# Linear-attention block in fp32: all engines' batch loops written out, and VectorE's work at the batch junction put in another order

### What is the reference?

```python
# x: (16, 256, 80, 80) fp32, 8 heads of 32 channels, N = 6400 tokens
xn = group_norm(x, G=32, eps=1e-5)               # no scale, no shift
xt = xn.reshape(b, c, -1).transpose(0, 2, 1)     # (16, 6400, 256)
q, k, v = split(xt @ qkv_w.T + qkv_b, 3)
q = relu(q);  k = relu(k + pos_enc)              # then to heads: (16*8, 6400, 32)
z = 1.0 / (einsum('bic,bc->bi', q, k.sum(axis=1)) + 1e-06)
kv = einsum('bjc,bjd->bcd', k, v)
out = einsum('bic,bcd,bi->bid', q, kv, z)
out = out @ proj_w.T + proj_b
y = x + from_tokens(out)
```

### Which lines change?

The programs of VectorE, ScalarE, GpSimd and SyncE are written out for all 16 batches, as TensorE's was, with constants in all waits. In VectorE's program, swin is filled by one product of 16 elements per partition straight from PSUM in place of a copy and four products of 4. The second pair of reciprocals (of blocks 8 to 12) has one in step 3 and one in step 4, and ScalarE's copy and VectorE's mix that follow it move to steps 4 and 5. The low part of M moves from the end of step 1 into step 2, behind the first key addition there. The statistics of the next images' blocks, one per step before, have none in steps 1 and 3 and two in steps 7 and 10.

```diff
@@ -247,13 +247,16 @@
             return (n, t - 2) if t >= 2 else (n - 1, t + NBLK - 2)
 
         def has_q(n, t):
-            return not (isinstance(n, int) and n == 0 and t < 2)
+            return n > 0 or t >= 2
 
         def stats_at(n, t):
             if first(n):
                 plan = ((0, 1), (2, 3), (4, 5), (6,), (7,), (8,), (9,), (10,), (11, 12))
-                return [(1, s) for s in plan[t]] if t < 9 else [(2, t - 9)]
-            return [(n + 1, t + 4)] if t < 9 else [(n + 2, t - 9)]
+            else:
+
+                plan = ((5,), (), (6,), (), (7,), (8,), (9,), (10, 11), (12,))
+            ahead = ((0,), (1, 2), (3,), (4,))
+            return [(n + 1, s) for s in plan[t]] if t < 9 else [(n + 2, s) for s in ahead[t - 9]]
 
         block = ctx.enter_context(nc.Block())
 
...
@@ -368,13 +367,10 @@
                 load_pos(0, t)
                 load_xs(1, t)
             next_xa(0, 0)
-            batch(0)
-            sp.wait_ge(setup_done, 1)
-            batch(1)
-            with sp.Fori(2, B - 2) as n:
+            for n in range(B):
+                if n == 1:
+                    sp.wait_ge(setup_done, 1)
                 batch(n)
-            batch(B - 2)
-            batch(B - 1)
             for t in range(NBLK + 2):
                 if t < NBLK:
                     load_xr(B - 1, t)
...
@@ -741,12 +737,11 @@
 
             def key_scale(n):
                 dve.wait_ge(ksum_done, n + 1)
+                places = swin[:, :, WIN:WIN + 32].rearrange("p c (d r) -> p c d r", d=2)[:, :, :, 0:HPC]
+                v.tensor_tensor(places, hmask[:].unsqueeze(1).unsqueeze(1).broadcast_to([P, CC, 2, HPC]),
+                                psX[:, 1, 0:CC].unsqueeze(2).unsqueeze(3).broadcast_to([P, CC, 2, HPC]),
+                                ALU.mult).then_inc(swin_ready, 1)
                 v.tensor_copy(ksc[:], psX[:, 1, 0:CC]).then_inc(ksc_ready, 1)
-                dve.wait_ge(ksc_ready, n + 1)
-                for c in range(CC):
-                    for d in (WIN, WIN + 16):
-                        last = v.tensor_scalar(swin[:, c, d:d + HPC], hmask[:], ksc[:, c:c + 1], None, ALU.mult)
-                last.then_inc(swin_ready, 1)
 
             def kv_masked(n):
                 dve.wait_ge(kv_done, n + 1)
...
@@ -767,11 +762,10 @@
                 dve.wait_ge(mh_ready, n + 1)
                 v.tensor_tensor(mhl[:, 1, :, :], mt[:], mhl[:, 0, :, :], ALU.subtract).then_inc(ml_ready, 1)
 
-            def invert(n, g):
+            def invert(n, g, parts=(0, 1)):
                 dve.wait_ge(zt_ready, 2 * n + g + 1)
-                for i in range(2):
-                    last = v.reciprocal(zt[:, g, i * HALF:(i + 1) * HALF], zt[:, g, i * HALF:(i + 1) * HALF])
-                last.then_inc(rc_ready, 1)
+                for i in parts:
+                    v.reciprocal(zt[:, g, i * HALF:(i + 1) * HALF], zt[:, g, i * HALF:(i + 1) * HALF]).then_inc(rc_ready, 1)
 
             def z_mixed(n, g):
                 dve.wait_ge(zh_ready, 2 * n + g + 1)
...
@@ -783,6 +777,8 @@
                     kv_masked(n - 1)
                 x_low_t(n, 2 * t)
                 key_add(n, 2 * t)
+                if t == 2 and not first(n):
+                    m_low(n - 1)
                 if t == 1 and not first(n):
                     invert(n - 1, 0)
                 else:
...
@@ -810,10 +806,7 @@
                     key_low(n, 2 * t + 1)
                 if t == 1 and not first(n):
                     m_total(n - 1)
-                    m_low(n - 1)
-                    for sn, s in stats_at(n, t):
-                        block_stats(sn, s)
-                if t == 3 and not first(n):
+                if t == 5 and not first(n):
                     z_mixed(n - 1, 1)
                 if t == 8:
                     gn_channels(n + 1)
...
@@ -890,9 +883,7 @@
             gn_offsets(0)
             gn_variance(0)
             gn_rstd(0)
-            batch(0)
-            batch(1)
-            with dve.Fori(2, B) as n:
+            for n in range(B):
                 batch(n)
             finish(B)
 
...
@@ -968,7 +959,7 @@
                 a(zt[:, g, :], psX[:, bank, :], ACT.Identity, bias=zeps).then_inc(zt_ready, 1)
 
             def z_high(n, g):
-                act.wait_ge(rc_ready, 2 * n + g + 1)
+                act.wait_ge(rc_ready, 4 * n + 2 * g + 2)
                 wait(act, zb_done, NBLK * (n - 1) + (NBLK if g else 8))
                 a(zmix[:, g, :], zt[:, g, :], ACT.Copy).then_inc(zh_ready, 1)
 
...
@@ -1007,7 +998,7 @@
                     save_q(*q_at(n, t), 1, 0)
                 if late:
                     m_high(n - 1)
-                if t == 3 and not first(n):
+                if t == 4 and not first(n):
                     z_high(n - 1, 1)
                 if t == 10:
                     gn_root(n + 1)
...
@@ -1041,9 +1032,7 @@
             gn_root(0)
             normalise(0, 0)
             xn_high(0, 0)
-            batch(0)
-            batch(1)
-            with act.Fori(2, B) as n:
+            for n in range(B):
                 batch(n)
             finish(B)
```

More of the change, by code:

```diff
@@ L227, in wait @@
         def wait(eng, s, v):
-            if not (isinstance(v, int) and v <= 0):
+            if v > 0:
                 eng.wait_ge(s, v)
         def first(n):
-            return isinstance(n, int) and n == 0
+            return n == 0
         def has_out(n, t):
-            return not (isinstance(n, int) and (n == 0 or (n == 1 and t < 2)))
+            return n > 1 or (n == 1 and t >= 2)
         def has_z(n, t):
-            return not (isinstance(n, int) and (n == 0 or (n == 1 and t < 1)))
+            return n > 1 or (n == 1 and t >= 1)
         def out_of(n, t):
@@ L268, in of @@
             def of(n):
-                return n % B if isinstance(n, int) else n
+                return n % B
             def load_xa(n, t):
@@ L297, in next_pos @@
                     return
-                sp.wait_ge(w_loaded, 16)
                 wait(sp, kt_ready, half_no(n, h))
@@ L340, in step @@
                         wait(sp, kt_ready, NHB * n)
-                        if isinstance(n, int) and n == 1:
+                        if n == 1:
                             sp.wait_ge(pos_stored[2], 16)
@@ L387, in _ @@
                 sp.wait_ge(xa_landed[s], landed2(B, 2) if s == 0 else landed2(B, 1) if s == 1 else 16 * B)
-                sp.wait_ge(xs_landed[s], landed2(B, (4, 5, LAST)[s]) if s < 2 else 16 * B)
+                sp.wait_ge(xs_landed[s], landed2(B, (6, 5, LAST)[s]) if s < 2 else 16 * B)
                 sp.wait_ge(pos_landed[s], pos_no(B, s) if s < 2 else 16 * B)
@@ L800, in step @@
                     scale_q(*z_of(n, t))
-                if t == 3 and not first(n):
-                    invert(n - 1, 1)
+                if t in (3, 4) and not first(n):
+                    invert(n - 1, 1, (t - 3,))
                 if t < LAST:
@@ L1095, in _ @@
             xn_low(0, 0)
-            batch(0)
-            batch(1)
-            with pool.Fori(2, B) as n:
+            for n in range(B):
                 batch(n)
```

### What did one profiled run look like?

How to read it: one execution, slowest core, us unless ns; L and a number is a source line. 1 busy time by engine, 2 the same in 40 slices (tenths; PEclk the granted TensorE clock), 3 DMA queues, 4 the chain that set the end, 5 groups by cost and what they waited for, 6 DMA issues and landing times.

```text
span 2908.7 us, 50163 instructions
## 1 busy us (share of the span) xinstructions
PE 2727.0 (94%) x16232; PEld 2303.3 (79%) x16232; DVE 2115.0 (73%) x2857; ACT 1756.5 (60%) x2565; POOL 1550.9 (53%) x998
## 2 busy tenths in 40 slices
PE   3889999999999999999999999999999999999997
PEld 2767878888787887878888787888878888787875
DVE  6667777777777777777776777777777777777765
ACT  2556656566565666656566665656656566665652
POOL 1435655555464555645555465555646555464544
PEclk9999999999999999999999999999999999999998
DMA  7555656566564665656466574665657466575655
GB/s 233 188 175 171 203 170 207 156 216 196 170 210 155 215 192 181 200 167 208 155 217 196 171 216 158 210 189 184 204 164 215 143 224 189 174 218 160 207 167 166
DMA packets 298173, 548.18 MB, mean 188 GB/s; under 512 B 21216, under 2 KB 41056, under 8 KB 297952
## 3 DMA queue, kind: packets, MB, share of 16 engines
q1 hardware_dynamic: 297952, 545.28, 59.9%
HBM read 433.79 MB, written 111.41 MB: 187 GB/s over the span
## 4 chain that ended last, share of the span: by engine, by line
PE 70%; issue 10%; DVE 9%; ACT 6%; POOL 3%; DMA 2%; SPq 1%; DVEq 0%; ACTq 0%; POOLq 0%
PE psX L482 15%; PE psK L420 15%; PE psX L442 14%; PE psG L432 10%; PE psG L434 5%; PE psT L411 5%; PE psX L458 3%; PE psX L468 2%; DVE kt L716 2%; ACT kt L937 2%; DVE kk L721 1%; DVE q L736 1%; DVE zt L773 1%; POOL kacc L1072 1%; POOL hl L1058 1%
## 5 line engine op out<-in xcount | busy, mean ns | idle before, releaser
L1058 POOL TENSOR_TENSOR hl<-xn,hl 128x512 fp32r<-128x512 f32 x386 | 502.8, 1325 | 676.2 <-ACT hl L926 676.2
L1072 POOL TENSOR_TENSOR kacc<-kacc,kt 128x512 f32<-128x512 f32 x368 | 535.9, 1456 | 544.0 <-ACT kt L937 544.0
L721 DVE TENSOR_TENSOR kk<-kt,kk 128x512 fp32r<-128x512 f32 x400 | 495.9, 1240 | 285.2 <-ACT kk L940 285.2
L420 PE MATMUL psK<-wqk,hl 128*128 128x256 f32 x4608 | 649.3, 291 | 17.1 <-DVE kt L716 11.9
L432 PE MATMUL psG<-kk,xt 128*128 128x512 f32 x1600 | 588.2, 401 | 30.4 <-DVE kk L721 30.1
L420 PEld LDWEIGHTS psK<-wqk,hl 128*128 128x128 f32 x4608 | 579.0, 192 | 26.6 <-issue 17.4
L442 PE MATMUL psX<-hl,wqk 128*128 128x512 f32 x2304 | 599.5, 395 | 0.0
L937 ACT ACTIVATE kt<-kt 128x512 f32<-128x512 f32 x400 | 252.9, 632 | 526.4 <-DVE kt L716 519.0
L482 PE MATMUL psX<-uhl,mhl 128*128 128x512 f32 (+1 forms) x2400 | 563.8, 384 | 7.1 <-POOL uhl L1076 6.2
L482 PEld LDWEIGHTS psX<-uhl,mhl 128*128 128x128 f32 x2400 | 440.1, 189 | 100.6 <-POOL uhl L1076 8.8
L442 PEld LDWEIGHTS psX<-hl,wqk 128*128 128x128 f32 x2304 | 407.2, 188 | 90.2
(11 more groups left out here) (88 smaller groups left out, 2547.6 us busy)
## 6 DMA issues: line engine op xcount, KB each, us to landing
xs<-in_x SPq DMA_DIRECT2D x198, 512.0 KB, 3.9
xa<-in_x SPq DMA_DIRECT2D x195, 512.0 KB, 4.8
xr<-in_x SPq DMA_DIRECT2D x192, 512.0 KB, 3.7
y<-xr SPq DMA_DIRECT2D x192, 512.0 KB, 5.0
posb<-pos_plus_bk SPq DMA_DIRECT2D x377, 256.0 KB, 2.9
posb<-in_pos SPq DMA_DIRECT2D x25, 256.0 KB, 2.8
pos_plus_bk<-posb SPq DMA_DIRECT2D x25, 256.0 KB, 3.7
q<-in_x SPq DMA_DIRECT2D x12, 512.0 KB, 5.6
```

The source lines that it names most:

```text
L420: last = mm(psK[:, i * C:(i + 1) * C], hl_of(t)[:, a, c, s:s + P], wqk[:, w, c, C:2 * C], start=(j == 0), stop=(j == len(terms) - 1))
L721: v.tensor_tensor(kk[:, hp, :, 1, :], kt[:, hp, :].rearrange("p (i n) -> p i n", i=TILES), kk[:, hp, :, 0, :], ALU.subtract).then_inc(kl_r ...
L1058: g.tensor_tensor(hl_of(t)[:, 1, :, s], xn[:, t % 2, :, s], hl_of(t)[:, 0, :, s], ALU.subtract).then_inc(xl_ready, 1)
L1072: g.tensor_tensor(both, both, kt[:, h % 2, :], ALU.add).then_inc(ks_done, 1)
```

### How long did it take before?

| | |
|---|---|
| median time | 2903.65 us |
| profiled execution's own time | 2910.53 us |
| its span | 2908.7 us |
| TensorE matmul (PE) busy | 2727.0 us, 94% |
| VectorE (DVE) busy | 2115.0 us, 73% |
| ScalarE (ACT) busy | 1756.5 us, 60% |
| GpSimd (POOL) busy | 1550.9 us, 53% |
| the chain that ended last, by engine | PE 70%, issue 10%, DVE 9%, ACT 6% |
| one reciprocal of 128x256 on VectorE | 1719 ns median, 64 of them |
| TensorE waits for the saved query, L468 on L946 | 40.4 us in 28 waits |
| TensorE waits for the key's low part, L432 on L721 | 30.1 us in 44 waits |
| granted TensorE clock, mean | 0.993 |

### What was expected?

TensorE, busy 94% of the span, was taken to bound the kernel, so only its idle time could be won. 20 + 12 + 25 - 6 = 51 us off 2903.65 gave about 2852 us, range 2830 to 2875.

### Did it help?

Faster: a run takes 1.7% less time than it did.

The changed kernel takes 2852.18 us (median, 2849.3 to 2853.84) against 2902.96 us of the kernel before in the runs of that comparison: a ratio of 0.9829, 95% interval 0.981 to 0.9848, 50.8 us off. The forecast was 2852 us.

The account below looks back on a forecast made before the run.

Parts of the forecast that it names:

- The loop turn: Start of a batch: ScalarE's 3.72 us stop goes when written out, 14 junctions of 1.44 us TensorE wait, 20 us.
- The product for the key sums: Batch junction: one product replaces four tiny ones, so denominators no longer start 0.82 us late, 15 times, 12 us.
- The split reciprocals: Second pair, split over two steps: TensorE waits of 0.75 and 0.92 us both go, 25 us; step 4 may return 6.
- The low part of M: Step 2: a new wait of 1.1 to 1.6 us replaces the old 1.31 us one; counted as nothing won.
- The statistics: Moved, two blocks in some steps; with one reciprocal in step 4 may bring back 0.4 us a batch, 6 us.
- The rival: Written-out programs stall for instructions, wait for M's low part reaches 3 us or more per junction: about 2925 us; slower 0.03.

### Why the prediction's time was right, and which of its terms were not

The main cause of the 50.8 us: TensorE bounds the kernel, and the change takes waits from in front of it at each of some 15 batch junctions. In the traces TensorE's idle time fell from 181.7 to 133.1 us for the same matmuls. The shares, each from a run: ScalarE's loop turn 20.0 us, the one product for the key sums 15.1 us, the split reciprocals (with the copy and the mix that follow them) 9.8 us. Together 44.9 us; the 5.9 us that remain, by subtraction and with no run of their own, belong to the rest of the change, the low part of M and the statistics. The executions of one kernel spread over some 2 to 9 us and the kernels were not all timed side by side, so each share is an estimate to within a few us. The period of a batch in the traces of the same kernels, 174.30 us before and 170.51 after, agrees: 1.50 us of the 3.79 go with the loop turn, 0.96 with the product, 0.77 with the reciprocals, and 0.56 remain.

- **The loop turn, forecast 20 us: right.** The prediction read it as ScalarE's stop of 3.72 us at the turn of its loop, with 1.44 us of TensorE idle behind it. With ScalarE's program alone written out the kernel took 2885.06 us against 2905.03, and TensorE's waits for the saved query fell from 28 to 15. With all four programs written out it took 2885.33 us: the other three loops added nothing that can be measured. The forecast counted 14 turns; 13 waits went. The Trainium skill's "Advanced Engine Details and Errata", under Control Flow Timing, gives a compare-and-branch as about 108 ns. The stop in the trace is 3.72 us, of which ScalarE waits some 2.2 us for TensorE in any case when there is no loop, which leaves some 1.5 us for the turn, far more than the branch alone; the measurement decides. What fills it no run here shows.
- **The product for the key sums, forecast 12 us, measured 15.1: right mechanism, a little small.** The prediction priced it at 15 times the 0.82 us by which the denominators started late behind four tiny products. With the copy and four small products put back the kernel took 2867.26 us, and TensorE started the denominators 0.86 us late again. In the profiled executions 13.0 us of the difference arise after the first junction, and of the rest, in the first batch, 1.0 us is the same wait.
- **The split reciprocals, forecast 25 less 6, so 19 us, measured 9.8: this step failed.** The prediction said that both waits go, 0.75 and 0.92 us, and that 0.4 us come back in step 4. But one reciprocal of 1.7 us ahead of the next transposed block still makes the key's low part late: TensorE waits 0.53 us in step 3 and 0.55 us in step 4. With both reciprocals put back into step 3 the kernel took 2862.02 us and showed 0.74 and 0.92 us: undoing the split costs 0.58 us of waits a batch, not the 1.27 us that the forecast comes to. So halving the work on VectorE left two thirds of TensorE's wait, because the half now stands in two steps and exceeds the slack of each.
- **The low part of M, forecast as nothing won: right in kind, 6 us too low.** The prediction saw that the wait of 1.31 us would be replaced by one for the low part of M. It put the new one at 1.1 to 1.6 us; it is 0.79 us. The addition of the key ended at 1283.0 by the forecast's clock, 0.35 us after TensorE wanted the low part, and the low part was taken as 0.7 to 1.3 us long; after the change that addition ends 0.09 us after TensorE wants the low part, and the low part takes 0.68 us at its new place, where GpSimd is idle, against 1.26 us before, begun beside a GpSimd operation. The trade is worth 0.52 us a batch, 7.8 us at 15 junctions, against the 5.9 us that the other shares leave.
- **The statistics cost nothing either way.** Put back to one block a step, in the new order, they left the time at 2851.62 us. Two blocks in steps 7 and 10 bring no new wait: TensorE waits 62 times for the key's low part with the statistics in either plan. What had made the 1.31 us wait was the low part of M and the statistics together, 1.26 and 1.27 us one behind the other ahead of the next transposed block, where VectorE is idle for 1.19 us in the changed kernel; with either alone there, TensorE shows no such wait. With the low part put back to the end of step 1 and the statistics kept off, the kernel took 2843.08 us: moving the low part, which the change did besides, cost 9.1 us of what it could have won.

The sum met the time, 2852 against 2852.18 us, by errors that cancelled: 3 us too little on the product and 6 us too little on the low part, against 9 us too much on the reciprocals. So the time was met by luck, while the loop turn and the product acted as the prediction said. The range of 2830 to 2875 us held. The rival, instruction stalls of the written-out programs and a wait of 3 us or more for the low part of M, at about 2925 us (5 us lost less 3.4 won, 15 times, comes to 2928), did not come. The waits that end in nothing the profile shows come to 0.7 us in all on VectorE and 0.2 us on GpSimd after the change, and ScalarE's 50.7 us of them before are gone; the one new one of TensorE's matmuls is the 0.79 us for the low part of M. The page's instruction queue moved 2.18 MB in 133 packets in both kernels.

### What carries over to other kernels?

When one engine bounds the kernel, list its waits over one period and price each by itself; but when work on a helper engine is split over two steps, ask for each step whether the half fits its slack, for a half that does not fit is paid for twice. Two operations that together make a wait in one gap need only one of them moved: move the one that nobody waits for (statistics), and leave the one that the bounding engine needs next. A loop of one engine can cost at every turn even where the others' loops are free, so look at the idle time that ends in "issue" at the first instruction of the body.

### What did the runs show of the hardware that was not expected?

With the four small products put back, each of 4 elements per partition, they took 3.33 us together on VectorE, where one product of 16 elements in the same place took 0.16 us. The four read SBUF alone. Here are the first three, one by one from narrow windows of the timeline, with GpSimd's operations at that time; the fourth is the rest of the 3.33 us, some 0.2 us:

```profile
1241.24 0.73 DVE L744 TENSOR_SCALAR swin<-hmask,ksc 128x4 f32<-128x4 f32 x1
1241.88 1.34 DVE L744 TENSOR_SCALAR swin<-hmask,ksc 128x4 f32<-128x4 f32 x1
1243.13 1.31 DVE L744 TENSOR_SCALAR swin<-hmask,ksc 128x4 f32<-128x4 f32 x1
```

```profile
1240.65 1.29 POOL L1048 TENSOR_TENSOR hl<-xn,hl 128x512 fp32r<-128x512 f32 x1
1241.90 1.29 POOL L1066 TENSOR_TENSOR uhl<-q_tail,uhl 128x512 fp32r<-128x512 f32 x1
1243.14 1.27 POOL L1059 TENSOR_TENSOR kacc<-kt 128x512 f32<-128x512 f32 x1
```

Each of the three long products ends within 0.05 us of the end of a GpSimd operation (1241.94, 1243.19 and 1244.41 us). At the last junction of this kernel GpSimd has a single operation, and after it nothing. The first product, beside that operation, took 1.25 us, and the other three 0.22 us each; the line gives the shortest, the median and the longest of the four in ns:

```profile
L744 DVE TENSOR_SCALAR swin<-hmask,ksc x4: 217/218/1249, 2781.6 to 2783.0; 128x4 f32<-128x4 f32 x4
```

```profile
2781.53 1.29 POOL L1066 TENSOR_TENSOR uhl<-q_tail,uhl 128x512 fp32r<-128x512 f32 x1 [5.20 <-ACT uhl L943]
```

The one product that replaced them reads the sums from PSUM, and took 0.16 us while GpSimd worked as well, as these rows of GpSimd's timeline in the changed kernel show (the product ran at 1232.28 us):

```profile
1230.64 2.55 POOL L1047 TENSOR_TENSOR hl<-xn,hl 128x512 fp32r<-128x512 f32 x2 [6.18 <-ACT hl L917]
1233.14 1.29 POOL L1065 TENSOR_TENSOR uhl<-q_tail,uhl 128x512 fp32r<-128x512 f32 x1
```

The low part of M, which reads SBUF twice, shows the same. In the kernel before it took 1250 ns in the median of its first 15 times, each begun beside a GpSimd operation that went on for some 0.7 us; the 16th time, with GpSimd idle, it took 693 ns. After the change GpSimd is idle beside all 16, and they took 681 to 693 ns. The two lines are of the kernel before and the row is GpSimd's beside the low part at 1281.21 us:

```profile
L768 DVE TENSOR_TENSOR mhl<-mt,mhl x15: 1237/1250/1325, 236.6 to 2675.1; 128x512 fp32r<-128x512 f32 x15
L768 DVE TENSOR_TENSOR mhl<-mt,mhl x1: 693/693/693, 2836.3 to 2836.3; 128x512 fp32r<-128x512 f32 x1
```

```profile
1279.52 2.40 POOL L1076 TENSOR_TENSOR uhl<-q,uhl 128x1024 fp32r<-128x1024 f32 x1 [0.42 <-ACT uhl L951]
```

The Trainium skill's "SBUF — State Buffer", in its section on the two sides of SBUF, describes the port pair that VectorE and GpSimd share as an exclusive lock held for a whole instruction, also against a VectorE operation with two SBUF inputs; these rows agree with it. So the same instruction of the same kernel is slow beside GpSimd's work and fast without it. What no run here separates is how much of the new product's 0.16 us is owed to its input in PSUM and how much to its being one instruction instead of four; the 15.1 us that the four products cost are measured.
